# First weights subtracted on GpSimd, w_lo products last, cols from ScalarE's queue, other warm-up products

**Profile.** One profiled execution on the slowest core, in us unless ns is written; L12 is line 12 of the kernel. 1 busy time (PEld: TensorE's weight loads), 2 busy tenths in 40 slices (PEclk: granted clock), 3 DMA queues, 4 the chain that ended last, 5 costly groups with the idle time before them and its releaser, 6 DMA issues.

```text
span 73.6 us, 1117 instructions
## 1 busy us (share of the span) xinstructions
PE 67.4 (92%) x321; PEld 53.8 (73%) x321; DVE 50.7 (69%) x135; ACT 48.7 (66%) x89; POOL 38.5 (52%) x47
## 2 busy tenths in 40 slices
PE   0996995999999999999999999999999999999950
PEld 0754754488786888999888888888866696699840
DVE  0345799664899696564556689479999939598840
ACT  6236996667887796755567778878893477657210
POOL 7672997499999969999800510000799400000000
PEclk9999999999999999999999999999999999999999
DMA  0878899999999995000000002300000000000034
GB/s 3 213 191 311 264 400 413 393 428 410 419 403 429 402 385 135 4 4 0 4 0 0 0 0 66 86 0 0 0 0 0 0 0 0 0 0 0 4 143 143
DMA packets 3894, 10.39 MB, mean 141 GB/s; under 512 B 488, under 2 KB 1008, under 8 KB 3376
## 3 DMA queue, kind: packets, MB, share of 16 engines
q1 hardware_dynamic: 3024, 6.40, 26.1%
q0 software_dynamic: 864, 3.93, 14.5%
HBM read 9.54 MB, written 0.52 MB: 137 GB/s over the span
## 4 chain that ended last, share of the span: by engine, by line
PE 78%; DVE 8%; DMA 7%; SPq 3%; issue 1%; DVEq 0%
PE Y L502 12%; PE Y L505 11%; PE Y L503 10%; PE Z L482 10%; PE Z L485 9%; PE Z L479 9%; DMA xT<-in_xT 7%; DVE w_hi L605 3%; PE S L532 3%; PE S L531 3%; PE S L551 2%; PE S L552 2%; DVE h_lo L790 2%; PE Z L574 2%; DVE ends L652 1%; PE S L574 1%
## 5 line engine op out<-in xcount | busy, mean ns | idle before, releaser
L418 ACT ACTIVATE Z<-Z,cols 128x512 f32<-128x512 f32 (+1 forms) x40 | 24.2, 607 | 15.6 <-PE Z L485 15.5
L790 DVE TENSOR_TENSOR h_lo<-Z,h_hi 128x512 fp32r<-128x512 f32 (+1 forms) x40 | 24.6, 616 | 10.8 <-ACT h_hi L428 7.2
L428 ACT ACTIVATE h_hi<-Z 128x512 fp32r<-128x512 f32 (+1 forms) x39 | 20.9, 538 | 0.0
L479 PE MATMUL Z<-x_hi,w_hi 128*128 128x512 f32 (+1 forms) x40 | 14.8, 369 | 1.5 <-POOL w_lo L339 0.9
L502 PE MATMUL Y<-h_hi,w_hi 128*128 128x512 f32 (+1 forms) x40 | 15.3, 381 | 0.0
L505 PE MATMUL Y<-h_lo,w_hi 128*128 128x512 f32 (+1 forms) x40 | 14.8, 371 | 0.2 <-DVE h_lo L790 0.2
L485 PE MATMUL Z<-x_hi,w_lo 128*128 128x512 f32 (+1 forms) x40 | 14.7, 368 | 0.0
L482 PE MATMUL Z<-x_lo,w_hi 128*128 128x512 f32 (+1 forms) x40 | 14.6, 366 | 0.0
L503 PE MATMUL Y<-h_hi,w_lo 128*128 128x512 f32 (+1 forms) x40 | 14.5, 364 | 0.0
L339 POOL TENSOR_TENSOR w_lo<-w,w_hi 128x512 fp32r<-128x512 f32 x9 | 11.4, 1284 | 1.4 <-DMA w_hi<-in_w 1.0
L374 POOL TENSOR_TENSOR W_lo<-W,W_hi 128x512 fp32r<-128x512 f32 x8 | 10.0, 1293 | 0.7 <-DMA W_hi<-in_W 0.7
(11 more groups left out here) (115 smaller groups left out, 70.0 us busy)
## 6 DMA issues: line engine op xcount, KB each, us to landing
w<-in_w SPq DMA_DIRECT2D x10, 256.0 KB, 6.4
W<-in_W SPq DMA_DIRECT2D x2, 1024.0 KB, 13.7
W_hi<-in_W POOLq DMA_DIRECT2D x2, 1024.0 KB, 12.0
w_hi<-in_w POOLq DMA_DIRECT2D x3, 512.0 KB, 9.0
xT<-in_xT SPq DMA_DIRECT2D x2, 256.0 KB, 3.9
x_hi<-in_xT POOLq DMA_DIRECT2D x1, 256.0 KB, 7.5
other<-summand SPq DMA_DIRECT2D x4, 64.0 KB, 2.0
out<-oT SPq DMA_DIRECT2D x1, 256.0 KB, 2.0
```

The lines of the kernel that those rows point to most:

```text
L418: nc.scalar.activation(Z[i % NZ][:, 0:n], Z[i % NZ][:, 0:n], ACT.Gelu_apprx_tanh, bias=cols[:, b:b + 1]).then_inc(h_ok, 1)
L428: nc.scalar.activation(h_hi[:, i % NH, 0:n], Z[i % NZ][:, 0:n], ACT.Copy).then_inc(hi_ok, 1)
L479: pe.matmul(o, w_hi[:, e, 0, ws], x_hi[:, xs, lo:hi], start=True, stop=False)
L790: nc.vector.tensor_tensor(h_lo[:, s, 0:n], Z[i % NZ][:, 0:n], h_hi[:, s, 0:n].bitcast(F32), ALU.subtract).then_inc(lo_ok, 1)
```

**Timings so far.**

| what | before |
|---|---|
| median of 3 runs | 76.26 us (75.25 to 76.54) |
| the profiled execution | 75.38 us |
| its span | 73.6 us |
| busy share of the span: TensorE, VectorE, ScalarE, GpSimd | 92%, 69%, 66%, 52% |
| granted TensorE clock, all slices | 1.00 |
| SyncE's issue of cols, start and length | 1.60 us, 0.43 us |
| ScalarE's rounding of w_hi part 0, start and length | 6.09 us, 0.63 us |
| first z product starts | 6.87 us |
| large products after the start-up, from one to the next | 0.23 us |

**Computes.**

```python
# stage 1: x (8,128,128); four experts + one shared, hidden size 512
gate = topk2(softmax(gate_in(mean tokens) @ gate_w * (1 + scale(cond)) + shift(cond)))
for e in range(4):
    out += gate[:, e] * mask[e] * (gelu_tanh(x @ ew1[e] + eb1[e]) @ ew2[e] + eb2[e])
x = x + out + gelu_tanh(x @ sw1 + sb1) @ sw2 + sb2
# stage 2: a1, b1, a2, b2 made from cond by LayerNorm, W1, gelu, W2
mid = gelu(x @ base_down + (x @ a2) @ b2.T)
x = x + x + mid @ base_up.T + (mid @ b1) @ a1.T
```

**Modification.** The load of `cols` goes from SyncE's queue to the head of ScalarE's. GpSimd subtracts `w_lo` of parts 0, 1 and 2 before it issues `load_hi(2)`; part 3 stands between `load_hi(3)` and `load_hi(4)`. VectorE no longer subtracts part 0, and rounds part 2 before the third token sum. For the first three chunks TensorE does the two products with `w_hi` first, and then the three with `w_lo`; the second product of the later stage alone waits for `w_lo`. The warm-up products read a small zero tile that VectorE clears, 7 of 512 columns, then two of 256.

```diff
         ones = sb("ones", [8, 128])
+        warm = sb("warm", [128, 128], F32R)
...
         def wait_split(eng, k):
-            if k < DVE_LO:
-                eng.wait_ge(w_lo_ok, k + 1)
-            else:
-                eng.wait_ge(w_lo_pool, k - DVE_LO + 1)
+            eng.wait_ge(w_lo_pool, k + 1)
...
             sp.dma_start(xT[:, half(0), :], xT_d[:, half(0), :]).then_inc(x_in[0], 16)
-            sp.dma_start(cols[:], cols_d).then_inc(cols_in, 16)
             load_w(0)
...
-            pool.wait_ge(w_in[1], 16)
+            for k in range(3):
+                weight_lo(k)
             load_hi(2)
-            weight_lo(1)
             load_hi(3)
+            weight_lo(3)
             load_hi(4)
-            for k in range(2, 5):
-                weight_lo(k)
+            weight_lo(4)
             pool.dma_start(x_hi[:, half(1), :], xT_d[:, half(1), :]).then_inc(x1_hi_in, 16)
...
+            act.dma_start(cols[:], cols_d).then_inc(cols_in, 16)
             act.wait_ge(consts_ok, 5)
...
-            def warm_up(products):
-                pe.wait_ge(consts_ok, 1)
+            def warm_up(products, columns):
+                pe.wait_ge(warm_ok, 1)
                 for _ in range(products):
-                    pe.matmul(Y[0][:], wide[:, 0:128], wide[:, 0:512], start=True, stop=True)
+                    pe.matmul(Y[0][:, 0:columns].rearrange("p (a n) -> p a n", n=128), warm[:],
+                              warm[:].unsqueeze(1).broadcast_to([128, columns // 128, 128]), start=True, stop=True)
...
-            def z_product(i):
+            def z_tiles(i):
                 hf, e, c, _ = unit(i)
                 lo, hi = SPAN[e]
-                n = hi - lo
-                if c == 0 and i > 0:
-                    wait_split(pe, 2 * ORDER.index(e))
-                    pe.wait_ge((x_lo_ok, x1_lo)[hf], 1)
+                o = Z[i % NZ][:, 0:HB * (hi - lo)].rearrange("p (b t) -> p b t", b=HB)
+                return o, (e, 0, slice(c * 128, (c + 1) * 128)), (half(hf), slice(lo, hi))
+            def z_first(i):
+                hf, e, c, _ = unit(i)
+                o, (e, f, ws), (xs, ts) = z_tiles(i)
+                if i == 0:
+                    pe.wait_ge(x0_hi, 1)
+                if c == 0:
+                    wait_hi(pe, 2 * ORDER.index(e))
                 if i >= NZ:
                     pe.wait_ge(lo_ok, i - NZ + 1)
-                o = Z[i % NZ][:, 0:HB * n].rearrange("p (b t) -> p b t", b=HB)
-                xs = half(hf)
-                ws = slice(c * 128, (c + 1) * 128)
-                if i == 0:
-                    pe.wait_ge(x0_hi, 1)
-                    wait_hi(pe, 0)
-                pe.matmul(o, w_hi[:, e, 0, ws], x_hi[:, xs, lo:hi], start=True, stop=False)
-                if i == 0:
-                    pe.wait_ge(x_lo_ok, 1)
-                pe.matmul(o, w_hi[:, e, 0, ws], x_lo[:, xs, lo:hi], start=False, stop=False)
-                if i == 0:
-                    wait_split(pe, 0)
-                pe.matmul(o, w_lo[:, e, 0, ws], x_hi[:, xs, lo:hi], start=False, stop=True).then_inc(z_ok, 1)
+                pe.matmul(o, w_hi[:, e, f, ws], x_hi[:, xs, ts], start=True, stop=False)
+                if c == 0:
+                    pe.wait_ge((x_lo_ok, x1_lo)[hf], 1)
+                pe.matmul(o, w_hi[:, e, f, ws], x_lo[:, xs, ts], start=False, stop=False)
+            def z_last(i):
+                _, e, c, _ = unit(i)
+                o, (e, f, ws), (xs, ts) = z_tiles(i)
+                if c == 0:
+                    wait_split(pe, 2 * ORDER.index(e))
+                pe.matmul(o, w_lo[:, e, f, ws], x_hi[:, xs, ts], start=False, stop=True).then_inc(z_ok, 1)
...
                 if c == 0:
-                    wait_split(pe, 2 * ORDER.index(e) + 1)
+                    wait_hi(pe, 2 * ORDER.index(e) + 1)
...
                 pe.matmul(o, w_hi[:, e, 1, ws], h_hi[:, s, 0:n], start=(c == 0), stop=False)
+                if c == 0:
+                    wait_split(pe, 2 * ORDER.index(e) + 1)
                 pe.matmul(o, w_lo[:, e, 1, ws], h_hi[:, s, 0:n], start=False, stop=False)
...
-            warm_up(6)
+            warm_up(7, 512)
             cond_turned()
-            warm_up(2)
+            warm_up(1, 256)
             cond_hidden()
-            for i in range(CHUNKS + LAG):
+            warm_up(1, 256)
+            for i in range(LAG):
+                z_first(i)
+            for i in range(LAG):
+                z_last(i)
+            for i in range(LAG, CHUNKS + LAG):
                 if i < CHUNKS:
-                    z_product(i)
+                    z_first(i)
+                    z_last(i)
                 for job in side.get(i, []):
                     job()
-                if i >= LAG:
-                    y_product(i - LAG)
+                y_product(i - LAG)
...
-            def sum_tokens():
+            def sum_tokens(g):
                 dve.wait_ge(x_in[0], 16)
                 dve.wait_ge(x_in[1], 16)
-                for g, (_, p0, n) in enumerate(REGIONS):
-                    nc.vector.tensor_reduce((ends[:, 0, :], middle, ends[:, 1, :])[g], xT[:, :, p0:p0 + n], AX.X, ALU.add).then_inc(pool_step, 1)
+                _, p0, n = REGIONS[g]
+                nc.vector.tensor_reduce((ends[:, 0, :], middle, ends[:, 1, :])[g], xT[:, :, p0:p0 + n], AX.X,
+                                        ALU.add).then_inc(pool_step, 1)
...
+            nc.vector.memset(warm[:].bitcast(F32), 0.0).then_inc(warm_ok, 1)
             layer_norm()
             normed()
             affine_cond()
             x_lo_part(0)
-            weight_lo(0)
             weight_hi(1)
-            sum_tokens()
+            sum_tokens(0)
+            sum_tokens(1)
             weight_hi(2)
+            sum_tokens(2)
```

More of the change, by code:

```diff
@@ L211, in moe_lowrank_kernel @@
         o_ok = sem("o_ok")
+        warm_ok = sem("warm_ok")
         probed = sem("probed")
@@ L226, in moe_lowrank_kernel @@
         w_hi_act = sem("w_hi_act")
-        w_lo_ok = sem("w_lo_ok")
         pool_step = sem("pool_step")
@@ L252, in moe_lowrank_kernel @@
         DVE_HI = (1, 2, 3)
-        DVE_LO = 1
         def w_part(tile, k):
@@ L605, in weight_hi @@
                 nc.vector.tensor_copy(w_part(w_hi, k), w_part(w, k)).then_inc(w_hi_ok, 1)
[L607 to L610, removed]
             def x_lo_part(hf):
```

**Predicted.** The prediction took almost unbroken TensorE work from about 20 us on as the bound, so the last stall ahead of it counts. The later w_lo of part 4 gave 76.26 + 2.4 = 78.7 us, between 77.0 and 80.2.

**After the run.** The edit cost 8.4% of the run time.

The changed kernel took 82.31 us, the median of 4 runs (81.79 to 83.27), beside 76.40 us for the kernel before in the same comparison: 1.084 times as long, with a 95% interval of 1.064 to 1.105.

What follows compares the result with a forecast made beforehand.

Steps and rivals of the forecast that it cites:

- the start's gain: First weights and w_lo of part 2: cols leaving SyncE's queue frees 0.43 us, TensorE about 0.9 us ahead at 13 us.
- the load would be issued near 10.9 us: GpSimd's load for part 4, behind three subtractions of 1.27 us: 10.1 us at the earliest, near 10.9 if VectorE's roundings are held.
- an estimated 6 us: Landing time of the third expert's rounded weights on GpSimd's queue, a little under the 7.26 us before the change.
- the predicted 17.0 us: Start of w_lo of part 4 on GpSimd, instead of 14.49; grown, h_lo of chunk 5 and TensorE move 2.5 us later.
- TensorE's delay would end with the stall: TensorE behind h_lo of chunk 5: 2.5 us later, nothing behind gives that back; no further term was added.
- about 0.9 us ahead at 13 us: TensorE's expected lead from the helped start, with w_lo of part 2 ready near 10.9 us, before TensorE asks.
- The predicted 2.4 us on top of 76.26: Whole kernel: the sum 76.26 + 2.4 = 78.7 us, from w_lo of part 4 starting later.

**Why the prediction had the way right and the size wrong.**

The main cause of the 82.31 us, beside 76.40 before, is one moved issue. GpSimd issues the load of the third expert's rounded weights at 10.76 instead of 7.23 us, behind three subtractions. Putting that single load back early, with all else as changed, gave 77.14 us, which the comparison does not tell from the kernel before; giving the kernel before the new order on GpSimd and nothing else gave 82.08 us.

- That the start's gain could not be kept, because the late load reaches TensorE through `w_lo` of part 4 (the subtraction that waits for this load), `grown` (a small power of the gate's softmax, behind it on GpSimd), and VectorE's list, where `h_lo` of chunk 5 stands behind `grown`: right. The subtraction for part 4, `grown` and `h_lo` of chunk 5 all start 5.14 us later (19.63 against 14.49, 22.49 against 17.35, 24.26 against 19.12). With the load as late but `grown` computed ahead of the subtraction, the kernel took 77.44 us.
- That the load would be issued near 10.9 us, behind three subtractions and two roundings held while GpSimd subtracts: right, 10.76 us; the first rounding took 1.38 us, where it took 0.42 us before the change, with no subtraction running on GpSimd.
- That the load would land in an estimated 6 us, because SyncE's loads would have got further by then: wrong, and the first mis-sized term. It took 8.8 us, more than the 7.26 us before the change. SyncE's loads had got further but were not through: with nothing else behind it in its queue the load still took 8.3 us, and only when SyncE's traffic was over did two loads of the same size take 3.9 and 4.6 us. Nor is it the later place alone: issued at 7.10 us in the otherwise changed kernel, the load took 8.4 us. Why it takes over 8 us beside this traffic, where it took 7.26, stays open. So `w_lo` of part 4 started at 19.63 instead of the predicted 17.0 us, and the shift was 5.1 instead of 2.5 us: 3.5 us from the later issue, as predicted, and 1.6 us more from the landing, where the prediction took 1.3 us off.
- That TensorE's delay would end with the stall: wrong by omission, and the second term. Within 3.1 us without work the granted clock fell to 0.50, and the next products ran at 0.43 instead of 0.23 us from one to the next, for 2.74 us more in the profiled execution. With 14 products of zeros in the stall the clock stayed at 1.00 and the kernel took 79.94 us, 2.4 us less.
- That TensorE would be about 0.9 us ahead at 13 us: not in this execution. The first gate product came at 14.55 us, before at 14.59 us, because the first products ran at 0.43 us apiece until 10.3 us, where the kernel before had 0.23 us from 7.8 us on. With the two later loads issued behind part 4's subtraction, and TensorE's program the same up to there, the products ran at 0.23 us from 6.6 us on and the first gate product came at 13.58 us; that lead was lost at the wait for the late weights.

The sum with the measured terms closes: 5.08 us at chunk 5's last product and 2.74 us of slow clock make 7.82 of the 7.9 us by which the span grew between the two profiled executions; the medians are 5.9 us apart. The predicted 2.4 us on top of 76.26 (10.9 + 6 - 14.49, which the prediction also gives rounded as 17.0 and 2.5) had the first term at half its size and the second at nothing.

The Trainium skill, page "TensorE: Matmul & The Clock Gate", section "HAM oscillation — how this bites in real kernels", tells of a wait on a load that leaves the products behind it at half clock. This case's trace agrees, with 0.50 granted behind a 3.1 us wait and 1.00 when that wait was filled.

**What to carry to other kernels.**

Before a queue's issue is moved behind work, follow what its landing releases on every engine whose list is in order; here an unrelated small power stood on GpSimd behind the work that waits for the load, and VectorE and TensorE waited for the power. Moving that power ahead took most of the loss away (77.44 us). A landing time read from one place in a kernel does not hold at another: look at whether the other queue is still busy in the new stretch. A predicted TensorE stall needs a look at a second term, the clock behind it: here a stall of 3.1 us cost 2.74 us more that way, and one of 1.21 us cost nothing more.

**What the runs showed of the hardware that was not expected.**

A load of 512 KB from GpSimd's queue took 8.8 us beside SyncE's traffic, 8.3 us with no other load of its own queue in flight, and 3.9 and 4.6 us once SyncE's loads were done.

The granted clock in the record is 1.00 from the start in every run, although the first products of the changed kernel follow each other at 0.43 us, the pace of the stretch that shows 0.50 later. With the same TensorE program up to there, the kernel with the later loads moved further back was at 0.23 us from 6.6 us on. That the record misses the clock's level at the start is likely from these distances, but no run here shows it; what sets the moment at which the products become faster stays open.
